# A graph network in f16 halves: layers 3 to 5 with W4, W5 and the sum of layer 3's halves as f16 products, and layer 4 staggered

## What was changed

Layer 3's evacuated sum, layer 4's evacuated product, its ReLU and the weights W4 and W5 are each split into an f16 high half (ScalarE) and low half (VectorE). The `eye2` product becomes two f16 products for each of four blocks, W4 three f16 products of 512 columns, W5 three of 128 columns for each block. The operands get power-of-two scales, with five small VectorE steps more in the scale chain of layer 4. The small products stand in later slots, and layer 4 is staggered: its first two units interleave, and W5 follows one unit behind W4. The diff:

```diff
@@ -37,6 +37,9 @@
 R_SLACK = 1.02
 TO_HALF = 2.0 ** -14
 EPS = 1e-5
+T4_ROOM = 2.0 ** -6
+W4_ROOM = 2.0 ** 5
+W5_ROOM = 2.0 ** 13
 ONE_BIT = 2.0 ** 23 + 1.0
...
@@ -142,6 +150,9 @@
         pT = ring[:, 1, 0:IT]
         gsrc = (pT, zT[:, :])
         gT = slot3[:, 6 * D:6 * D + 4 * IT].rearrange("p (h s n) -> p h s n", h=2, s=2)
+        tH = gT[:, 0]
+        mH = gT[:, 1]
+        w45_halves = slot3[:, 6 * D + 4 * IT:6 * D + 4 * IT + 4 * P].rearrange("p (w s n) -> p w s n", w=2, s=2)
         tmp = ring[:, 1, IT:IT + CG * D].rearrange("p (c f) -> p c f", c=CG)
         y32 = flat(z_hi, 1, F32).rearrange("p (c f) -> p c f", c=CG)
         yI = ring[:, 0, CG * D:CG * D + 2 * IT].rearrange("p (h n) -> p h n", h=2)
...
@@ -396,8 +411,7 @@
                 act.wait_ge(z_mm, it + (4 * l - 3))
                 if relu:
                     act.wait_ge(z_split, it + 4 * (l - 1))
-                    nc.scalar.activation(tmp[:, :, 0:Q], z_bank(l, it, Q), ACT.Relu,
-                                         scale=mm[:, l + 1:l + 2]).then_inc(z_act, 1)
+                    nc.scalar.activation(tmp[:, :, 0:Q], z_bank(l, it, Q), ACT.Relu).then_inc(z_act, 1)
                 else:
                     nc.scalar.activation(z_hi[:, l % 2, bass.ds(it * CG, CG), 0:width],
                                          z_bank(l, it, width), ACT.Copy,
@@ -409,25 +423,47 @@
                 nc.scalar.activation(again[b % 2], again[b % 2], ACT.Copy,
                                      accum_out=degree[:, b:b + 1]).then_inc(deg_row, 1)
-            def mid(it):
+            def t_hi(l, it):
+
+                act.wait_ge(t_ready, it + (4 * (l - 1) + 1))
+                if l == 3 and it > 0:
+                    act.wait_ge(z_mm, it + 4 * 3 - 4)
+                if l == 4:
+                    act.wait_ge(z_mm, 4 * 3)
+                    if it > 0:
+                        act.wait_ge(mid_mm, it)
+                src, scale = (zT[:, :], mm[:, 4:5]) if l == 3 else (pT, tmul4[:, 0:1])
+                nc.scalar.activation(tH[:, 0, :], src, ACT.Copy, scale=scale).then_inc(t_high, 1)
+
+            def mid_hi(it):
                 act.wait_ge(mid_mm, it + 1)
-                nc.scalar.activation(zT[:, :], work[:, it, :], ACT.Relu).then_inc(mid_relu, 1)
+                if it > 0:
+                    act.wait_ge(z_mm, it + 4 * 3)
+                nc.scalar.activation(mH[:, 0, :], work[:, it, :], ACT.Relu).then_inc(mid_high, 1)
             act.wait_ge(z_scale, 1)
             for it in range(G):
                 hi(1, it, P)
-            for l in range(2, 5):
-                act.wait_ge(z_scale, l)
-                for it in range(G):
-                    if l == 4:
-                        mid(it)
-                    hi(l, it, Q if l == 2 else P, relu=l == 3)
-                    if l == 2:
-                        row_degrees(2 * it)
-                        row_degrees(2 * it + 1)
-                    else:
-                        row_degrees(CG * (l - 1) + it)
+            act.wait_ge(z_scale, 2)
+            for it in range(G):
+                hi(2, it, Q)
+                row_degrees(2 * it)
+                row_degrees(2 * it + 1)
+            act.wait_ge(z_scale, 3)
+            for it in range(G):
+                t_hi(3, it)
+                hi(3, it, P, relu=True)
+                row_degrees(CG * 2 + it)
+            act.wait_ge(z_scale, 4)
+            for k in range(G + 1):
+                if k < G:
+                    t_hi(4, k)
+                if k > 0:
+                    hi(4, k - 1, P)
+                if k < G:
+                    mid_hi(k)
+                    row_degrees(CG * 3 + k)
             act.wait_ge(z_scale, 5)
             with act.Fori(0, G) as it:
                 hi(5, it, P)
@@ -631,6 +667,15 @@
                     scalar=mm[:, l + 1:l + 2], in1=z_hi[:, l % 2, c, 0:width], op0=ALU.mult,
                     op1=ALU.subtract).then_inc(z_split, 1)
+            def scale_of_t4():
+
+                step(nc.vector.tensor_scalar(tinv4[:, :], gmax[:, 4:5], K[:, 7:8], TINY * TO_HALF, ALU.mult, ALU.max))
+                step(nc.vector.tensor_scalar(tinv4[:, :].bitcast(I32), tinv4[:, :].bitcast(I32), EXPONENT, None,
+                                             ALU.bitwise_and))
+                step(nc.vector.reciprocal(tmul4[:, :], tinv4[:, :]))
+                step(nc.vector.tensor_scalar(tmul4[:, :], tmul4[:, :], T4_ROOM, None, ALU.mult))
+                step(nc.vector.tensor_tensor(wboth[:, :], wboth[:, :], tinv4[:, :], ALU.mult))
+
             def take_scale(l):
                 step(nc.vector.tensor_scalar(zinv[:, l:l + 1].bitcast(I32), bnd[:, l:l + 1].bitcast(I32), EXPONENT,
@@ -640,8 +685,12 @@
                     dve.wait_ge(z_scale, 1)
                 else:
                     step(nc.vector.reciprocal(zmul[:, l:l + 1], zinv[:, l:l + 1]))
-                    nc.vector.tensor_tensor(mm[:, l:l + 1], zmul[:, l:l + 1], zinv[:, l - 1:l],
-                                            ALU.mult).then_inc(z_scale, 1)
+                    if l == 5:
+                        nc.vector.tensor_scalar(mm[:, 5:6], zmul[:, 5:6], zinv[:, 4:5], wboth[:, 0:1], ALU.mult,
+                                                ALU.mult).then_inc(z_scale, 1)
+                    else:
+                        nc.vector.tensor_tensor(mm[:, l:l + 1], zmul[:, l:l + 1], zinv[:, l - 1:l],
+                                                ALU.mult).then_inc(z_scale, 1)
                     dve.wait_ge(z_scale, l - 1)
             def next_scale(l):
@@ -650,6 +699,8 @@
                 dve.wait_ge(gmax_done, l - 1)
                 step(nc.vector.tensor_scalar(bnd[:, l + 1:l + 2], gmax[:, l:l + 1], K[:, l + 1:l + 2], TINY * TO_HALF,
                                              ALU.mult, ALU.max))
+                if l == 4:
+                    scale_of_t4()
                 take_scale(l + 1)
             def own_maxima():
@@ -737,11 +788,38 @@
                 if l == 3:
                     dve.wait_ge(z_act, it + (4 * l - 3))
                     c = bass.ds(it * CG, CG)
-                    loop_step(nc.vector.tensor_copy(z_hi[:, 1, c, 0:Q], tmp[:, :, 0:Q]), it, 1, 1)
+                    step(nc.vector.tensor_copy(z_hi[:, 1, c, 0:Q], tmp[:, :, 0:Q]))
                     nc.vector.tensor_tensor(z_hi[:, 1, c, Q:P], tmp[:, :, 0:Q], z_hi[:, 1, c, 0:Q],
                                             ALU.subtract).then_inc(z_split, 1)
                 else:
                     lo(l, it, Q if l == 2 else P)
+
+            def t_lo(l, it):
+
+                dve.wait_ge(t_high, 4 * (l - 3) + it + 1)
+                src, scale = (zT[:, :], mm[:, 4:5]) if l == 3 else (pT, tmul4[:, 0:1])
+                nc.vector.scalar_tensor_tensor(out=tH[:, 1, :], in0=src, scalar=scale, in1=tH[:, 0, :], op0=ALU.mult,
+                                               op1=ALU.subtract).then_inc(t_split, 1)
+
+            def mid_lo(it):
+
+                dve.wait_ge(mid_high, it + 1)
+                nc.vector.scalar_tensor_tensor(out=mH[:, 1, :], in0=work[:, it, :], scalar=0.0, in1=mH[:, 0, :],
+                                               op0=ALU.max, op1=ALU.subtract).then_inc(mid_split, 1)
+
+            def middle_weights():
+
+                step(nc.vector.tensor_scalar(wpow[:, :], cnorm[:, 4:6], TINY, None, ALU.max))
+                step(nc.vector.tensor_scalar(wpow[:, :].bitcast(I32), wpow[:, :].bitcast(I32), EXPONENT, None,
+                                             ALU.bitwise_and))
+                nc.vector.tensor_scalar(wboth[:, :], wpow[:, 0:1], wpow[:, 1:2], 1.0 / (T4_ROOM * W4_ROOM * W5_ROOM),
+                                        ALU.mult, ALU.mult)
+                step(nc.vector.reciprocal(wrec[:, :], wpow[:, :]))
+                for k, (w, room) in enumerate(((W4, W4_ROOM), (W5, W5_ROOM))):
+                    step(nc.vector.tensor_scalar(w, w, wrec[:, k:k + 1], room, ALU.mult, ALU.mult))
+                    step(nc.vector.tensor_copy(w45_halves[:, k, 0], w))
+                    nc.vector.tensor_tensor(w45_halves[:, k, 1], w, w45_halves[:, k, 0],
+                                            ALU.subtract).then_inc(w45_split, 1)
             def degrees():
@@ -795,11 +873,25 @@
                     nc.vector.tensor_reduce(wmax[:, 0:1], w6s[:, :], AX.X, ALU.max, apply_absolute_value=True)
                     nc.vector.tensor_reduce(wmax[:, 1:2], w7s[:, :, :], AX.XY, ALU.max,
                                             apply_absolute_value=True).then_inc(wmax_done, 1)
-                with dve.Fori(0, G) as it:
-                    evacuate(l, it, relu=l == 2)
-                    split(l, it)
-                if l == 3:
-                    steps[0] += G
+                    middle_weights()
+                if l == 2:
+                    with dve.Fori(0, G) as it:
+                        evacuate(2, it, relu=True)
+                        split(2, it)
+                elif l == 3:
+                    for it in range(G):
```

(100 more changed lines are left out.)

## What the kernel has to compute

```python
h = jnp.maximum(_layernorm(x), 0.0)
z = relu(adj @ (h @ W1))        # 256 -> 128
z = relu(adj @ (z @ W2))        # 128 -> 128
z = relu(adj @ (z @ W3))        # 128 -> 64
z = relu(adj @ (z @ W4))        # 64 -> 128
z = relu(adj @ (z @ W5))        # 128 -> 128
z = relu(adj @ (z @ W6))        # 128 -> 256
x = x + z
h = jnp.maximum(_layernorm(x), 0.0)
adj_hat = adj + eye(n)
degree = adj_hat.sum(axis=1)
x = x + relu((degree**-0.5)[:, None] * adj_hat * (degree**-0.5)[None, :] @ h @ W)
```

## Baseline

| what | value |
| --- | --- |
| time, median of 3 runs | 380.19 us (380.18 to 381.0) |
| the profiled execution: its own time | 379.74 us |
| its span | 377.9 us |
| TensorE (PE) busy | 370.0 us, 98% |
| VectorE (DVE) busy | 152.1 us, 40% |
| ScalarE (ACT) busy | 150.2 us, 40% |
| granted TensorE clock, mean | 0.999 of full speed (2.4 GHz) |
| PE share of the chain that ended last | 77% |
| evacuation of a bank by VectorE (L615, L617) | 0.69 us |
| ReLU of W4's product by ScalarE (L415) | 0.60 us |
| low half of `z` by VectorE (L629, 128 x 512) | 0.75 us |
| start to start of a narrow unit, layer 3 and layer 4 | 6.47 us and 7.68 us |

### Profiler output for the unedited kernel

How to read it: one execution, slowest core, us unless ns; L and a number is a source line. 1 busy time by engine, 2 the same in 40 slices (tenths; PEclk the granted TensorE clock), 3 DMA queues, 4 the chain that set the end, 5 groups by cost and what they waited for, 6 DMA issues and landing times.

```text
span 377.9 us, 5004 instructions
## 1 busy us (share of the span) xinstructions
PE 370.0 (98%) x1858; PEld 188.4 (50%) x1860; DVE 152.1 (40%) x335; ACT 150.2 (40%) x185; POOL 44.9 (12%) x100
## 2 busy tenths in 40 slices
PE   7999999999999999999999999999999999999995
PEld 6554545365555445444454444544555555555552
DVE  2688998698111132321151541055653311311112
ACT  2899899960443253433320000123134420411401
POOL 2435755200000000000003001011101000000000
PEclk9999999999999999999999999999999999999999
DMA  7996676415345565334000000000000010010101
GB/s 227 385 322 232 232 254 232 173 29 222 110 150 186 222 232 215 114 125 188 18 2 0 0 0 2 0 0 2 1 0 0 3 55 2 0 55 2 55 2 56
DMA packets 10323, 38.77 MB, mean 103 GB/s; under 512 B 960, under 2 KB 6080, under 8 KB 6336
## 3 DMA queue, kind: packets, MB, share of 16 engines
q1 hardware_dynamic: 10304, 38.51, 28.4%
HBM read 36.41 MB, written 2.10 MB: 102 GB/s over the span
## 4 chain that ended last, share of the span: by engine, by line
PE 77%; ACT 8%; DVE 4%; DMA 4%; issue 4%; POOL 3%; SPq 1%; DVEq 0%; ACTq 0%
PE acc L986 18%; PE acc L988 18%; PE acc L987 18%; PE acc L1012 6%; DMA ring<-in_adj_t 4%; PE acc L1015 3%; ACT at_hi L359 3%; PE acc L1026 3%; ACT at_lo L352 3%; PE acc L934 1%; DVE at_lo L584 1%; PE acc L1063 1%; PE work L1046 1%; PE work L1159 1%; POOL colz L300 1%
## 5 line engine op out<-in xcount | busy, mean ns | idle before, releaser
L986 PE MATMUL acc<-at_lo,z_hi 128*128 128x512 f16 (+1 forms) x256 | 97.0, 379 | 0.0
L987 PE MATMUL acc<-at_hi,z_lo 128*128 128x512 f16 (+1 forms) x256 | 97.0, 379 | 0.0
L988 PE MATMUL acc<-at_hi,z_hi 128*128 128x512 f16 (+1 forms) x256 | 97.0, 379 | 0.0
L584 DVE SCALAR_TENSOR_TENSOR at_lo<-ring,ascale,at_hi 128x2048 f16<-128x2048 f32 x16 | 37.5, 2347 | 7.2 <-ACT at_hi L359 7.0
L988 PEld LDWEIGHTS acc<-at_hi,z_hi 128*128 128x128 f16 x256 | 25.0, 98 | 30.2
L986 PEld LDWEIGHTS acc<-at_lo,z_hi 128*128 128x128 f16 x256 | 25.2, 98 | 28.1 <-issue 0.7
L987 PEld LDWEIGHTS acc<-at_hi,z_lo 128*128 128x128 f16 x256 | 25.0, 98 | 27.9 <-issue 0.3
L359 ACT ACTIVATE at_hi<-ring,ascale 128x2048 f16<-128x2048 f32 x16 | 31.8, 1992 | 2.2 <-POOL ascale L304 2.2
L1012 PE MATMUL acc<-at_hi,z_hi 128*128 128x512 f16 x128 | 30.8, 380 | 0.0
L409 ACT ACTIVATE ring<-ring 128x2048 f32<-128x2048 f32 x16 | 30.4, 1901 | 0.2 <-DMA ring<-in_adj 0.2
L934 PE MATMUL acc<-ring,z_lo 128*128 128x512 f32 x64 | 29.4, 597 | 0.8 <-DMA ring<-in_adj_t 0.6
(11 more groups left out here) (192 smaller groups left out, 404.0 us busy)
## 6 DMA issues: line engine op xcount, KB each, us to landing
ring<-in_adj SPq DMA_DIRECT2D x16, 1024.0 KB, 4.8
ring<-in_adj_t SPq DMA_DIRECT2D x15, 1024.0 KB, 4.8
xs<-in_x SPq DMA_DIRECT2D x3, 512.0 KB, 10.7
out<-xs SPq DMA_DIRECT2D x3, 512.0 KB, 2.9
ring<-in_adj_t SPq DMA_DIRECT2D x2, 512.0 KB, 6.6
xs<-in_x SPq DMA_DIRECT2D x2, 256.0 KB, 5.2
w7s<-in_L_gnn_W SPq DMA_DIRECT2D x1, 256.0 KB, 3.1
out<-xs SPq DMA_DIRECT2D x1, 256.0 KB, 2.1
```

The lines of the kernel that those rows point to most:

```text
L584: nc.vector.scalar_tensor_tensor(out=at_lo[:, c, :], in0=ring[:, c % CG, :], scalar=ascale[:, c:c + 1], in1=at_hi[:, c, :], op0=ALU.mult, ...
L986: nc.tensor.matmul(out_, zh, b, start=first, stop=False)
L987: nc.tensor.matmul(out_, zl, a, start=False, stop=False)
L988: return nc.tensor.matmul(out_, zh, a, start=False, stop=last)
```

## On the chip

The kernel now needs 1.3% less time.

| what | before | after |
| --- | --- | --- |
| time, median of 4 runs each | 380.36 us (380.18 to 381.0) | 375.24 us (375.15 to 375.35) |
| ratio, with 95% interval | | 0.9866 (0.9851 to 0.9881) |
| span of the profiled execution | 377.9 us | 373.3 us |
| TensorE busy | 370.0 us | 364.8 us |
| VectorE, ScalarE busy | 152.1, 150.2 us | 163.9, 155.3 us |

What follows compares the result with a forecast made beforehand. The prediction took TensorE, busy for 98% of the span, to bound the kernel. It summed 380.2 us before, minus 6.3 gained, plus 1.4 of waits, to 375.3 us, range 373.2 to 378.2.

Steps and rivals of the forecast that it cites:

- the gross gain: Layers 3 to 5: small products per group fall from 3.1 to 1.85 us; with weight-load delays gone, about 6 us over four groups.
- It hardly waits in layers 3 to 5: TensorE in layers 3 to 5: almost no waiting, so every microsecond of its small products counts in full.
- The conversions are hidden by the order: Per group, two more conversions of 0.6 to 0.75 us on ScalarE and VectorE; later slots and stagger hide nearly all.
- The narrow products: Layer 3 and W5: 0.06 us per 128- or 64-column f16 product; 0.5 for layer 3's eight, 0.7 for W5's twelve.
- The way to the other side: Narrow f16 products take 0.11 us each, giving back 4 us, plus two microseconds more waits: 381.5 us; slower had chance 0.03.
- The wait at the start of layer 4: First W4 product: operand ready near t + 10.7, TensorE there near t + 9.5, a wait of 1.2 us.
- The 0.2 at layer 5: Start of layer 5: TensorE was expected to wait 0.2 us.
- VectorE's splitting of W4 and W5 lies in its idle time: Layer 2: VectorE splits W4 and W5 while otherwise idle; the forecast's sum held no cost for it.
- what the f32 products gave up: Per group, f32 time that goes: 0.94 us for layer 3's eye product, 2.15 us for W4 and W5.
- four times 1.25 and twelve times 0.1: Layers 3 to 5: 1.25 us less per group, and about 0.1 more each time an f32 weight load no longer delays.

## Review

### Why the prediction came out right

The kernel takes 375.2 us where 375.3 were forecast. The main cause holds: TensorE is the bound, and layers 3 to 5 hold it for less time. From the start of layer 3 to layer 5's own first small product (the stretch, below) it took 69.35 us before and 63.67 after, 5.7 us less; about 1 us of that was lost again ahead of layer 3. But the sum is right through errors that cancel, which is luck, and one of its reasons was wrong.

- **Two causes, not one.** The forecast put the gross gain (6.3 us) down to cheaper products. With the new order alone, all products left in f32, the stretch fell from 69.35 to 67.02 us and the time to 377.5 us: 2.3 of the 5.7 us are order. The other 3.35 are products: 4 x (0.61 + 0.21 + 0.22) = 4.2 us for the sum of halves (0.84 to 0.23), W4 (0.86 to 0.65) and W5 (0.89 to 0.67), less a new wait of 0.76 at the start of layer 4. With layer 3's sum alone put back into f32 the stretch took 66.14, so that sum brought 2.5 us and W4 with W5 0.9.
- **"It hardly waits in layers 3 to 5"** is the step that failed. Before, TensorE reached these products in layers 3 and 4 ahead of their operand, by 0.13 to 0.2 us in most units and by 0.37 at the first W4 (in layer 5 it did not). Most of the wait hid under the modelled 0.38 us of the product in flight, since the next can start 0.22 us after it, so the view of waits listed 0.2 us in all; and the weight load, whose operand is the evacuated tile, could not run ahead, and the product took 0.1 longer. The forecast counted both as the price of f32. With nothing but the slots one block later (two for W5) in the kernel before, it took 378.3 us against 380.0, and layer 3's unit 6.25 us instead of 6.47. An f32 sum of halves in time costs 0.84, not 0.94, and W4 with W5 1.75, not 2.15.
- **The conversions are hidden by the order.** This was right: with the f16 halves at the old slots the kernel took 390.2 us, 14.1 us of it waits for low halves. Order and f16 are not two gains side by side: f16 loses 10 us without the order.
- **The narrow products.** The estimate was 0.06 us each whatever their width; the rows show 0.056 for 128 columns and 0.03 for 64, each with a weight load of its own, so layer 3's eight take 0.23 us and not 0.5: 1.1 us better over four groups. Put back into f32, layer 3's sum cost 2.4 us, 377.6. The way to the other side, 0.11 us a product whatever its columns, is out (its terms, 375.3 + 4 + 2, also give 381.3 and not the 381.5 stated). The Trainium skill ("TensorE: Matmul & The Clock Gate", Back-to-back issue gap) gives N / 2.4 + 2.5 ns at the full clock as the isolated gap, by which an estimate is 55.8 and 29.2 ns; the trace agrees. The same section states about 81 ns for 128 columns when each has its weight load; the 0.056 us here differ, and the measurement decides.
- **The wait at the start of layer 4** was forecast at 1.2 us and is 0.76. The operand is ready 10.5 us after the layer starts (forecast 10.7), TensorE is there at 9.8 (forecast 9.5). Without the five scale steps 0.15 us of it was left. The 0.2 at layer 5 is 0.15: its own first small product starts at 193.37, and counted from 179.58 by products it would at 193.22. With the order alone, all in f32, the same 0.15 was there, so it is the order's and not the conversions'.
- **"VectorE's splitting of W4 and W5 lies in its idle time"** was wrong. VectorE had 1.43 us free before layer 2's first evacuation, the split takes 2.4, and TensorE loses 0.9 us there: a wait of 0.8, and 0.1 in the product whose weight load came late. Moved behind that group it costs nothing: 374.3 us, and the product starts with no wait. The error was to read idle time from the share of the stage and not from the gap in front of the very operation.

Term by term: the f16 products came out 1.2 us cheaper than forecast (1.1 of it layer 3's eight), and what the f32 products gave up 0.9 less, 0.6 of that because in layer 5 the last group's W4 and W5 had never waited and took 1.75 us, not 2.15. So the gross gain is 6.6 us and not 6.3, the waits are 0.9 and not 1.4, and 1.0 was lost ahead of layer 3, where the forecast had nothing: 4.7 us in the trace against 4.9 forecast. (The forecast's own terms, four times 1.25 and twelve times 0.1, add up to 6.2.)

### What to carry to other kernels

Where a small product feeds on what another engine has just made, compare its start with the count of products in front of it, and look at the weight load's row: here waits of 0.13 us, shorter than what was left of the product in flight, showed in no list of waits. Moving such slots by one block (W5's by two) cost nothing and was worth 1.7 us here. Splitting an f32 product into f16 halves paid in TensorE time only where the slots left room for the conversions, here 2.35 us from the start of the unit; and what prepares constants belongs in a gap that is as long as it, not just on an engine that is mostly idle. Price each split by itself: layer 3's sum as f16 products brought 2.4 us, while W4 and W5, with a wait at the start of layer 4 and the split of their weights in layer 2, brought nothing that shows as built (377.6 us with them and layer 3's sum in f32, 377.5 with all in f32 in the same order) and by an estimate from these runs some 0.9 us with that split moved.

### What the runs showed of the hardware

An f16 product of 64 columns, with a weight load of its own each time, was issued every 0.03 us (eight in 0.23 us), one of 128 columns every 0.056: weight loads did not set the pace, though each shows 0.098 us in its row. An f32 product whose weights were ready had its load start 0.22 us before it, behind the stream; where the weights came late, the load started with its product and the four products of layer 3's sum in a group (eight records) took 0.94 us instead of 0.84.
